# Ten rounding-remainder subtractions move from GpSimd to VectorE in a fused two-layer attention and MLP kernel

### What is the reference?

```python
x = x + _L0_xattn_ref(_layernorm(x), ctx, Wq, bq, Wk, bk)   # q, k from ctx; softmax(q k^T); layernorm(x) @ attention^T
x = x + _L0_ffn_ref(_layernorm(x), weight, bias)            # weight made ternary, times its scale
x = x + _L1_xattn_ref(_layernorm(x), ctx, mask, Wq, Wk, Wv, Wo)  # 16 heads, 8 key/value heads, softmax, Wo
x = x + _L1_ffn_ref(_layernorm(x), w_gate, w_up, w_down)    # silu(gate)*up, best 2 of every 4 kept, down
# x: (4, 512, 512), ctx: (4, 512, 256), all float32
```

### What was edited?

The remainders of the steps `XS` (four in each pair) and of the steps `CTS` of pair 1 (two) are written by VectorE, at the same place of the same lists; those of `CTS` in pair 0 were written there already. Each is a subtraction of 128x1024 elements.

```diff
@@ GpSimd
-                    elif op in SPLITS and not (op == "CTS" and pair == 0):
+                    elif op in SPLITS and op not in ("CTS", "XS"):
                         dst, src = split_halves(e)
                         pool.wait_ge(hi_done, cnt.value("hi", at["hi"] + 1))
                         pool.tensor_tensor(dst[1], src, dst[0].bitcast(F32), ALU.subtract)\
-                            .then_inc(ctx_split if op == "CTS" else piece_split if op in ("WP", "XS") else w_split, 1)
+                            .then_inc(piece_split if op == "WP" else w_split, 1)
@@ VectorE
-                    if op == "CTS":
-                        if pair == 0:
-                            dst, src = split_halves(e)
-                            low(dst, src, at["hi"], ctx_split)
+                    if op in ("CTS", "XS"):
+                        dst, src = split_halves(e)
+                        low(dst, src, at["hi"], ctx_split if op == "CTS" else piece_split)
```

### What does the profiler show before the change?

One profiled execution on the slowest core, in us unless ns is written; L12 is line 12 of the kernel. 1 busy time (PEld: TensorE's weight loads), 2 busy tenths in 40 slices (PEclk: granted clock), 3 DMA queues, 4 the chain that ended last, 5 costly groups with the idle time before them and its releaser, 6 DMA issues.

```text
span 1643.2 us, 23620 instructions
## 1 busy us (share of the span) xinstructions
PE 1590.6 (97%) x7586; PEld 1303.4 (79%) x7586; DVE 957.7 (58%) x2035; ACT 768.3 (47%) x1484; POOL 631.7 (38%) x582
## 2 busy tenths in 40 slices
PE   6799999999999999999989999999999999999998
PEld 4577888888888788888867788888888887888886
DVE  4676666666566646434558665666666665634543
ACT  5355555555554642332255655555555554422321
POOL 5533323333332543532475333323323323633532
PEclk8899999999999999999989999999999999999999
DMA  4000100000100211201140001000001011201101
GB/s 176 26 20 33 33 0 32 32 0 32 32 13 1 77 56 35 77 33 44 39 164 2 19 33 33 31 1 32 32 0 32 13 39 52 77 26 52 64 1 52
DMA packets 18746, 63.41 MB, mean 39 GB/s; under 512 B 1920, under 2 KB 2432, under 8 KB 18560
## 3 DMA queue, kind: packets, MB, share of 16 engines
q1 hardware_dynamic: 18544, 61.61, 11.1%
q10 hardware_dynamic: 144, 1.05, 0.2%
HBM read 58.46 MB, written 4.19 MB: 38 GB/s over the span
## 4 chain that ended last, share of the span: by engine, by line
PE 85%; DVE 6%; ACT 4%; issue 2%; POOL 2%; DMA 0%; POOLq 0%; SPq 0%; ACTq 0%; DVEq 0%
PE bank L635 56%; PE bank L760 10%; PE bank L797 9%; PE bank L654 8%; PE bank L729 2%; DVE area L942 1%; ACT area L858 1%; DVE xn L1090 1%; ACT xn L878 1%; ACT area L908 1%; ACT prob L840 1%; DVE prob L1033 1%; POOL xt L594 0%; DVE x L1058 0%; POOL prob L586 0%
## 5 line engine op out<-in xcount | busy, mean ns | idle before, releaser
L635 PE MATMUL bank<-xt,area 128*128 128x512 f32 x2304 | 538.5, 390 | 1.8 <-DVE prob L1068 1.4
L635 PE MATMUL bank<-area 128*128 128x512 f32 x1968 | 530.5, 405 | 2.3 <-DVE area L942 1.4
L635 PEld LDWEIGHTS bank<-xt,area 128*128 128x128 f32 x2304 | 431.2, 188 | 92.8 <-DVE prob L1068 2.2
L635 PEld LDWEIGHTS bank<-area 128*128 128x128 f32 x1968 | 347.3, 189 | 64.8 <-DVE area L942 2.3
L589 POOL TENSOR_SCALAR prob<-prob,srec,any_valid 128x512 f32<-128x512 f32 x256 | 195.6, 769 | 505.4 <-DVE srec L1043 504.1
L942 DVE TENSOR_TENSOR area<-bank,area 128x512 fp32r<-128x512 f32 x400 | 272.2, 689 | 187.0 <-ACT area L858 178.3
L594 POOL TENSOR_TENSOR area<-raw,area 128x512 fp32r<-128x512 f32 (+2 forms) x146 | 228.0, 1581 | 170.0 <-ACT area L908 169.7
L840 ACT ACTIVATE prob<-prob,smin 128x512 f32<-128x512 f32 x256 | 185.0, 723 | 194.1 <-DVE smin L1033 194.1
L760 PE MATMUL bank<-area 128*128 128x512 f32 x768 | 219.0, 394 | 3.1 <-DVE area L942 3.1
L858 ACT ACTIVATE area<-bank 128x512 fp32r<-128x512 f32 x304 | 177.1, 588 | 95.6 <-PE bank L654 95.5
L599 POOL TENSOR_TENSOR area<-prob,area 128x512 fp32r<-128x512 f32 x64 | 110.7, 1760 | 226.5 <-ACT area L923 226.5
(11 more groups left out here) (77 smaller groups left out, 1128.0 us busy)
## 6 DMA issues: line engine op xcount, KB each, us to landing
raw<-in_L_ffn_w_gate_up SPq DMA_DIRECT2D x32, 512.0 KB, 3.3
raw<-in_L_xattn_Wqkv SPq DMA_DIRECT2D x16, 768.0 KB, 4.3
raw<-in_L_xattn_Wo SPq DMA_DIRECT2D x16, 512.0 KB, 3.3
raw<-in_L_ffn_w_down SPq DMA_DIRECT2D x16, 512.0 KB, 3.4
raw<-in_x_cols SPq DMA_DIRECT2D x8, 512.0 KB, 6.4
x<-in_x SPq DMA_DIRECT2D x4, 1024.0 KB, 5.6
out<-x SPq DMA_DIRECT2D x8, 512.0 KB, 2.8
raw<-in_ctx_cols SPq DMA_DIRECT2D x4, 512.0 KB, 3.7
```

The lines of the kernel that those rows point to most:

```text
L635: last = nc.tensor.matmul(dst, w, m, start=(k, i) == (0, 0), stop=(k, i) == (len(pairs) - 1, 2))
```

### How fast was the old version?

| | |
|---|---|
| median of 3 runs | 1645.18 us (1643.41 to 1645.33) |
| the profiled execution's own time | 1644.99 us |
| its span | 1643.2 us |
| PE, matmuls | 1590.6 us busy (97%) |
| PEld, weight loads | 1303.4 us (79%) |
| DVE (VectorE) | 957.7 us (58%) |
| ACT (ScalarE) | 768.3 us (47%) |
| POOL (GpSimd) | 631.7 us (38%) |
| chain that ended last | PE 85%, DVE 6%, ACT 4%, issue 2%, POOL 2% |

### What happened to the run time?

The edit hardly moved the run time (+0.16%).

The kernel after takes 1647.01 us (median of 20 runs, 1645.99 to 1648.93) against 1644.49 us before (median of 20 runs, 1643.40 to 1647.88, taken beside it): ratio 1.0016 with a 95% interval of 1.0009 to 1.0023, so 2.5 us slower, 1.5 to 3.8 by the interval. Against the 1645.18 us shown ahead it is 1.8 us.

What follows compares the result with a forecast made beforehand. The prediction took TensorE as the bound (97% busy, 85% of the chain that ended last), with the loops unchanged. Opening +1 and crossing +0.2 summed to +1.2, so 1646.4 us, range 1641.5 to 1650.

Steps and rivals of the forecast that it cites:

- The opening: Opening, batch 1: VectorE's subtractions delay row minima and ScalarE's copies, wasting GpSimd's earlier end; transposes near 43, net +1 us.
- the forecast's own 7.36 us of products: Opening: products beginning near 36.5 instead of 33.34 were taken to fill 7.36 us before the transposes of batch 1.
- The selection ends 4 us earlier, and little arrives: Crossing between the pairs: without GpSimd's two context subtractions the selection ends about 4 us earlier, but little reaches TensorE.
- The end of that wait: Crossing: TensorE's wait for an eviction, ending at 826.75 before, was to end about 0.3 us earlier.
- its copy precedes the eviction that TensorE waits for: Crossing: the load of x's second piece is issued 5 us later, and its copy comes before the eviction TensorE awaits.
- the 1.24 of the price: Price of one moved subtraction: 1.24 us on VectorE (two took 2.48) against about 2.4 on GpSimd.
- The last minima: Crossing: the two later subtractions on VectorE delay the last row minima by about 0.5 us.
- The sum: Whole kernel: opening +1 and crossing +0.2 make +1.2 us, 1646.4 us.
- The other side: Opening's copies not held up give 3.5 us, crossing's 4 partly: 1640 us; faster by over 0.2% had chance 0.15.

### Why was the prediction right, and where its sum was too small?

**Main cause.** VectorE does the moved column subtractions at their place in its list, ahead of the row minima and evictions for which TensorE then waits, and that costs more than it gives that GpSimd is rid of them. The four column subtractions of pair 1 weigh most: moved alone they cost 2.7 us (0.7 to 3.8), those of pair 0 alone 1.0 (-0.8 to 2.3), and the two context subtractions alone gave 1.8 back. The three add up to +1.9; the whole change measured +2.5 us (1.5 to 3.8). With the same ten subtractions on VectorE, but the eight column pieces taken later in its order, the kernel was 3.8 us faster than before. Part of that is a higher clock in one place; by the distances in the opening and the crossing alone, which leave that place out, it is 2.8 us.

**The opening: +1, right in kind, and near in size partly by luck.** The forecast was that VectorE's subtractions would hold up the row minima of batch 1, with them ScalarE's exponentials and its copy of the first transposed tile, so that the early end of GpSimd's normalizations is wasted: copy at 33, products at 36.5, transposes of batch 1 at 43. The trace has 33.20, 36.84 and 43.10; from the first score product to these transposes it is 24.35 us after and 23.48 before, +0.87. But 36.5 and the forecast's own 7.36 us of products make 43.9, not 43. It came out because the products took 6.43 us: the mean granted clock over them was 0.88, against 0.76 over the 7.36 us before. The last normalization ended at 40.80 and not near 38, since GpSimd had to wait for VectorE's statistics; the products hid that. With the same column subtractions taken later on VectorE the distance fell to 21.69 us, so their place in the order makes the loss here. About 0.45 of the 2.66 us between the two may have another cause: the first subtraction took 1.65 us beside a normalization on GpSimd and 1.20 when taken later.

**The selection ends 4 us earlier, and little arrives: right.** The selection keeps the best 2 of every 4 hidden values, and the crossing between the pairs waits for it. Beside GpSimd's two context subtractions one flag operation had taken 3.96 us and another 2.50; they now take 1.75 and 0.42. The load of x's second piece was forecast to be issued 5 us later, because VectorE splits the context only after the selection. It is issued 10.9 us after the first down product (at 820.36), against 5.8 before (at 814.48), and ScalarE waits 3.2 us for it. With the contexts moved alone the wait for the second key projection ended only 1.04 us earlier; with the first context split inside the selection 1.96 us more arrived. So the late load held back much of the gain, which was shown and not only argued.

**The end of that wait: 0.3 earlier forecast, 0.47 later measured.** This is the mis-sized term, and the step is "its copy precedes the eviction that TensorE waits for". Behind the copy stands also the piece's subtraction, on VectorE, ahead of that eviction; it took 2.07 us and not the 1.24 of the price. The forecast doesn't say whether its 0.3 counts this subtraction. With 1.24 in place of 2.07 the wait would have ended 0.36 earlier than before (an estimate from these rows), so the 0.83 between them is about the whole miss of 0.77. From the first down product to the second key projection it was 18.08 us before, 18.55 after, 17.04 with the contexts moved alone and 19.49 with the column pieces of pair 1 moved alone: the contexts give 0.9 to 1.0 and the column pieces take 1.4 to 1.5, whichever comes first.

**The last minima: 0.5 later, right in kind.** From the first scores of pair 1 to the third transposed tile it is 17.87 us before and 18.28 after, +0.41; the same 18.28 with pair 1's column pieces moved alone, and 17.86 to 17.87 in every kernel without them at that place.

**The sum.** It was +1.2, the interval of the measured loss is 1.5 to 3.8. The three distances above give 0.87 + 0.47 + 0.41 = 1.75. The other 0.8 of the median lies in none of them, and the forecast has no term for the clock. The executions differ in it: the mean granted clock was 0.9887 over the 20 executions of the kernel after and 0.9905 over 31 of the kernel before. Among those 31 the time fell by about 0.6 us for each 0.001 of clock (1645.7 us at 0.989, 1643.5 at 0.992). By that slope, which is an estimate, the lower clock goes with about 1 us. That a changed wait brings the lower clock was not shown.

**The other side.** The way to a faster kernel was named as copies that aren't held up in the opening and a load that doesn't hold the crossing, 1640 us. With the column pieces later on VectorE the kernel took 1640.81 us (before, beside it, 1644.58), and with the first context inside the selection as well 1637.97 us (before, beside it, 1645.32). Both kernels move subtractions within VectorE's order, so they show that this gain was there to be had, and that the change as it stood didn't get it.

### What carries over to other kernels?

When work moves to an engine that does it in half the time, price its place in that engine's order and not its length alone: the same ten subtractions on VectorE made the kernel 2.5 us slower, and 3.8 us faster with eight of them at another place of its list (a part of that by the clock). What an operation waits for (here ScalarE's copy, and behind it a load) is waited for by everything behind it on the engine. And a signal that lets a load start is part of the price: the split that frees a buffer has to come early even where its own result isn't needed yet (here that was worth 1.96 us).

### What did the runs show of the hardware that was not expected?

**VectorE's subtraction and GpSimd's hold each other up in the crossing.** In the kernel after, GpSimd's remainders of the hidden tiles run beside VectorE's column subtractions. Timeline rows, first GpSimd's third and fourth remainder, then VectorE's two column subtractions:

```profile
823.84 2.28 POOL L599 TENSOR_TENSOR area<-prob,area 128x512 fp32r<-128x512 f32 x1
...
826.08 2.25 POOL L599 TENSOR_TENSOR area<-prob,area 128x512 fp32r<-128x512 f32 x1
```

```profile
823.77 1.22 DVE L942 TENSOR_TENSOR xt<-raw,xt 128x1024 fp32r<-128x1024 f32 x1
...
825.13 2.07 DVE L942 TENSOR_TENSOR xt<-raw,xt 128x1024 fp32r<-128x1024 f32 x1
```

The second subtraction started 1.3 us into GpSimd's operation and ended 1.1 us after that operation's end at 826.1, about one undisturbed length (1.22) later. GpSimd's own operations took 2.28 and 2.25 where their shortest took 1.28: each began just behind or during a subtraction and ended 1.1 us after its end. With pair 1's column pieces moved alone the second subtraction came without a gap behind the first. Then both took 1.21 us, and it was GpSimd's third remainder, begun 0.02 us behind the first of them, that ended only 1.1 us after both:

```profile
824.89 3.45 POOL L599 TENSOR_TENSOR area<-prob,area 128x512 fp32r<-128x512 f32 x1
```

The Trainium skill, "SBUF — State Buffer", states in its section "Who interferes with whom" that a VectorE instruction with two inputs in SBUF contends with a GpSimd instruction that reads SBUF, and in "Summary: rules for kernel authors" that the second one to issue is blocked until the first finishes. The crossing agrees, by these rows. The opening doesn't, as far as its rows go. There the subtraction at 22.43 took 1.65 us although a normalization on GpSimd had begun at 22.32 and ran to 23.89, where a full wait would have made it about 2.7. With the column pieces taken later the first subtraction (at 22.73) took 1.20 us, no longer than undisturbed, although this normalization had still 0.7 us to run:

```profile
21.88 1.57 POOL L586 TENSOR_SCALAR prob<-prob,srec 128x512 f32<-128x512 f32 x1
```

GpSimd's spans are rough, so these rows don't say whether the normalization ended earlier than its row or let VectorE pass before its end.

**The same wait, two clocks.** TensorE waited 3.07 us before the second key projection with the contexts moved alone, and 3.06 us with the column pieces taken later. The rows of the two kernels, from their timelines:

```profile
824.43 5.46 PE L635 MATMUL bank<-area,wqk 128*128 128x512 f32 x12 [3.07 <-DVE area L1010]
```

```profile
823.21 2.98 PE L635 MATMUL bank<-area,wqk 128*128 128x512 f32 x12 [3.06 <-DVE area L1015]
```

The same 12 matmuls took 5.46 us in the first, where the stretch from 824.5 to 829 shows a granted clock of 0.50 (1.2 GHz), and 2.98 us in the second, where the stretch from 823.3 to 826 shows 1.00 (2.4 GHz). So in these two executions 2.5 us hang on a clock that the length of the wait just before doesn't decide. The profiled execution of the kernel after had another such place, 30 us behind the crossing, where 6 matmuls took 0.92 us more than before and the next 24 took 0.72 more (the row is of the 6):

```profile
884.39 2.54 PE L635 MATMUL bank<-area 128*128 128x512 f32 x6
```

The stretch from 884.4 to 886.9 shows a mean granted clock of 0.59. Before, the 6 matmuls took 1.62 us, behind a wait of 1.61 us; after, the wait was 1.77. The kernel with the later column pieces waited 1.76 us there and took 1.64. The 0.92 and 0.72 us here and the 1.75 of the three distances are together about the 3.3 us between the spans of the two profiled executions (1643.2 and 1646.5); the execution after lay 1.26 us above the median of its kernel, so its span overstates the loss. With differences of a microsecond or two, distances between instructions of the changed stretch tell more than one span.
